# Grouping TensorE products by their number of rows in a fused image-and-text model

## The diff under test

Within a unit all parts of 128 rows now come ahead of all parts of 64 rows (`a_f1`, `a_qk`, `a_v`, `a_s`, `a_ht`, `b_v`, `c_g`); before, they came in two or more rounds, one for each pair of outputs, sample or tile. Where several outputs share a bank, only the first product into the bank has the start flag and only the last has the stop flag (not in `a_s`). In `a_s` and `a_v` neighbouring products write to partitions 0 to 63 and 64 to 127 by turns; in `a_v` they did so before as well, in `a_s` all products of one sample came ahead of those of the other. The number, the sizes and the operands of the products stay, but for the half of the rows in which some 64-row parts lie.

```diff
-            def split_product(outs, lhs, rhs, last=None):
+            def split_product(outs, lhs, rhs, last, halves=(0, 1, 0), banks=None):
+                banks = banks or list(range(len(outs)))
                 for n, out_ap in enumerate(outs):
-                    pe.matmul(out_ap, lhs(n, 0, slice(0, 128)), rhs(n, 0, slice(0, 128)), start=True, stop=False)
+                    pe.matmul(out_ap, lhs(n, 0, slice(0, 128)), rhs(n, 0, slice(0, 128)), start=banks[n] not in banks[:n],
+                              stop=False)
                 for n, out_ap in enumerate(outs):
-                    half = slice(n % 2 * 64, n % 2 * 64 + 64)
-                    m = pe.matmul(out_ap, lhs(n, 1, half), rhs(n, 1, half), start=False, stop=True)
-                if last is not None:
-                    m.then_inc(last, 1)
+                    half = slice(halves[n] * 64, halves[n] * 64 + 64)
+                    m = pe.matmul(out_ap, lhs(n, 1, half), rhs(n, 1, half), start=False,
+                                  stop=banks[n] not in banks[n + 1:])
+                m.then_inc(last, 1)
@@ a_f1
-                for first in range(2):
-                    split_product([t[:, n, first * TA:(first + 1) * TA] for n in range(3)],
-                                  lambda n, kc, r: w_tff1[r, kc, (2 * n + first) * 128:(2 * n + first + 1) * 128],
-                                  lambda n, kc, r: src[r, kc, :], fill_sem(w, ("a_f1", j)) if first else None)
+                places = ((0, 0), (1, 0), (0, 1), (1, 1), (2, 0), (2, 1))
+                split_product([t[:, bank, half * TA:(half + 1) * TA] for bank, half in places],
+                              lambda n, kc, r: w_tff1[r, kc, (2 * places[n][0] + places[n][1]) * 128:
+                                                      (2 * places[n][0] + places[n][1] + 1) * 128],
+                              lambda n, kc, r: src[r, kc, :], fill_sem(w, ("a_f1", j)), (0, 1, 0, 1, 0, 0),
+                              [bank for bank, _ in places])
@@ a_qk
-                split_product([t[:, n, 0:TA] for n in range(2)], lambda n, kc, r: w_tqkv[r, kc, n * 128:(n + 1) * 128],
-                              lambda n, kc, r: x1T[r, kc, :])
-                split_product([t[:, 0, TA:2 * TA]], lambda n, kc, r: w_tqkv[r, kc, 2 * 128:3 * 128],
-                              lambda n, kc, r: x1T[r, kc, :], fill_sem(w, ("a_qk", 0)))
+                split_product([t[:, 0, 0:TA], t[:, 1, 0:TA], t[:, 0, TA:2 * TA]],
+                              lambda n, kc, r: w_tqkv[r, kc, n * 128:(n + 1) * 128],
+                              lambda n, kc, r: x1T[r, kc, :], fill_sem(w, ("a_qk", 0)), banks=[0, 1, 0])
@@ a_v
-                for s in range(GS):
-                    tokens = slice(s * NI, (s + 1) * NI)
-                    for kc in range(2):
+                for kc in range(2):
+                    for s in range(GS):
+                        tokens = slice(s * NI, (s + 1) * NI)
                         for odd in range(2):
                             rows = slice(64 * odd, 64 * odd + 64)
                             r = rows if kc else slice(0, 128)
                             m = pe.matmul(t[rows, s * HC:(s + 1) * HC], x1T[r, kc, tokens], wv[r, kc, odd],
-                                          start=(kc == 0), stop=(kc == 1))
+                                          start=(kc == 0 and s == 0), stop=(kc == 1 and s == GS - 1))
@@ a_s
-                for half in range(2):
-                    s = 2 * t2 + half
-                    for c, (rows, heads_of) in enumerate(A_PARTS):
+                for c, (rows, heads_of) in enumerate(A_PARTS):
+                    for half in range(2):
+                        s = 2 * t2 + half
                         m = pe.matmul(t[64 * half:64 * half + NI, heads_of.start * NI:heads_of.stop * NI],
@@ a_ht
-                for tile in range(TILES_B):
-                    cols = slice(tile * 128, (tile + 1) * 128)
-                    pe.transpose(t[:, tile, 0:128], hv[:, 0, cols], w_ident[:, :])
-                    m = pe.transpose(t[:, tile, 128:D], hv[0:64, 1, cols], w_ident[0:64, 0:64])
+                for rows, c, to in ((slice(0, 128), 0, slice(0, 128)), (slice(0, 64), 1, slice(128, D))):
+                    for tile in range(TILES_B):
+                        m = pe.transpose(t[:, tile, to], hv[rows, c, tile * 128:(tile + 1) * 128], w_ident[rows, rows])
@@ b_v
-                for n in range(2):
-                    split_product([t[0:N, bank, n * D:(n + 1) * D] for bank in range(2)],
-                                  lambda bank, kc, r: bT[r, kc, (2 * bank + n) * N:(2 * bank + n + 1) * N],
-                                  lambda bank, kc, r: w_qkv[r, kc, 2 * D:3 * D],
-                                  fill_sem(w, ("b_v", 0)) if n else None)
+                split_product([t[0:N, s % 2, s // 2 * D:(s // 2 + 1) * D] for s in range(GS)],
+                              lambda s, kc, r: bT[r, kc, (s % 2 * 2 + s // 2) * N:(s % 2 * 2 + s // 2 + 1) * N],
+                              lambda s, kc, r: w_qkv[r, kc, 2 * D:3 * D], fill_sem(w, ("b_v", 0)), (0, 1, 0, 1),
+                              [0, 1, 0, 1])
@@ c_g
-                for s in range(GS):
-                    split_product([t[0:N, s * k14:(s + 1) * k14]], lambda n, kc, r: cT[r, kc, s * N:(s + 1) * N],
-                                  lambda n, kc, r: w_cgate[r, kc, :], fill_sem(w, ("c_g", 0)) if s == GS - 1 else None)
+                split_product([t[0:N, s * k14:(s + 1) * k14] for s in range(GS)],
+                              lambda s, kc, r: cT[r, kc, s * N:(s + 1) * N],
+                              lambda s, kc, r: w_cgate[r, kc, :], fill_sem(w, ("c_g", 0)), (0,) * GS, [0] * GS)
```

## The program it belongs to

```python
# D = 192; tokenizer: 64 tokens of each of 16 images, 12 heads of 16
def ff(y):
    return gelu(y @ ff1_w + ff1_b) @ ff2_w + ff2_b
def sparse_attn(y):
    q, k, v = split(y @ qkv_w + qkv_b)                     # v in a_v, q and k in a_qk
    scores = einsum('bwqhd,bwkhd->bwhqk', q, k) * dh**-.5  # a_s
    o = einsum('bwhqk,bwkhd->bwqhd', softmax(scores), v)
    return o @ proj_w + proj_b
x = sparse_attn(ff(x)) + identity                          # ff1 in a_f1.0
x = ff(x) + x                                              # ff1 in a_f1.1
h = concatenate([x, txt])                                  # 96 tokens a sample; turned in a_ht
# second block: gated convolution (a_in, a_out), attention with 12 heads of 16 (b_*, v in b_v), feed-forward
# third block: attention with 12 heads of 64 and gates (c_*, the gates' product in c_g)
```

## Where the time went without the edit

| what | value |
| --- | --- |
| time, median of 3 runs | 715.99 us (715.19 to 716.35) |
| the profiled execution: its time, its span | 717.95 us, 716.2 us |
| TensorE matmuls busy | 624.8 us, 87% of the span |
| TensorE weight loads busy | 415.7 us, 58% |
| VectorE busy | 432.9 us, 60% |
| ScalarE busy | 295.5 us, 41% |
| GpSimd busy | 59.2 us, 8% |
| chain that ended last | TensorE 75%, VectorE 12%, ScalarE 7%, issue 4% |
| of it line 678 (`a_s`), line 664 (`a_v`) | 5% and 2% |
| 60 to 160 us: TensorE busy, granted clock | 80.39 us, 0.77 |
| 300 to 400 us: TensorE busy, granted clock | 94.69 us, 1.00 |

### Its profile

The page is one execution under the profiler, slowest core; times in us unless marked ns, Lnnn a source line. Parts: engine busy times, 40 slices in busy tenths (PEclk is TensorE's granted clock), DMA queues, the critical chain, the costliest instruction groups (busy, mean ns, idle before and its releaser), DMA issues.

```text
span 716.2 us, 10672 instructions
## 1 busy us (share of the span) xinstructions
PE 624.8 (87%) x4163; PEld 415.7 (58%) x4163; DVE 432.9 (60%) x875; ACT 295.5 (41%) x394; POOL 59.2 (8%) x56
## 2 busy tenths in 40 slices
PE   3779876989899989999998898999997989999796
PEld 2535545635656765557667565566674564766465
DVE  2112656426546586658684775667783877783984
ACT  0112221532335354357372453546453444552563
POOL 0011000011020103200000112100101010000000
PEclk9875688976999999999999999999999878999999
DMA  4596000100000000001000000000000000000000
GB/s 123 154 218 191 1 6 6 40 0 1 1 7 1 0 1 2 1 0 46 6 2 20 1 1 1 1 1 1 1 1 18 1 1 0 1 2 18 0 1 18
DMA packets 13442, 16.01 MB, mean 22 GB/s; under 512 B 6683, under 2 KB 10958, under 8 KB 13006
## 3 DMA queue, kind: packets, MB, share of 16 engines
q1 hardware_dynamic: 11790, 14.12, 7.6%
q10 hardware_dynamic: 1600, 1.18, 0.5%
HBM read 14.11 MB, written 1.18 MB: 21 GB/s over the span
## 4 chain that ended last, share of the span: by engine, by line
PE 75%; DVE 12%; ACT 7%; issue 4%; SPq 1%; POOL 1%; DMA 0%; ACTq 0%; DVEq 0%; POOLq 0%
PE ps L519 18%; PE ps L522 12%; PE ps L794 8%; PE ps L678 5%; PE ps L849 4%; DVE smax L1439 3%; PE ps L618 3%; DVE pr L1441 3%; PE ps L580 2%; PE ps L839 2%; PE ps L946 2%; PE ps L965 2%; PE ps L923 2%; PE ps L664 2%; PE ps L633 2%
## 5 line engine op out<-in xcount | busy, mean ns | idle before, releaser
L1439 DVE TENSOR_REDUCE smax<-ps 96x12 f32<-96x1152 f32 x32 | 43.2, 1351 | 32.8 <-PE ps L839 24.4
L519 PE MATMUL ps<-w_cqkv,cT 128*128 128x512 f32 (+1 forms) x136 | 59.7, 569 | 0.9 <-ACT squares L1154 0.5
L1124 ACT ACTIVATE pT<-ps 96x1152 f32<-96x1152 f32 x32 | 36.0, 1125 | 43.5 <-PE ps L849 43.3
L1118 ACT ACTIVATE pr<-pr 96x1152 f32<-96x1152 f32 x32 | 37.1, 1159 | 25.6 <-DVE pr L1441 25.5
L1449 DVE TENSOR_REDUCE psum<-pr 96x12 f32<-96x1152 f32 x32 | 42.9, 1341 | 2.1 <-ACT pr L1118 2.0
L1441 DVE TENSOR_TENSOR pr<-ps,smax 96x1152 f32<-96x1152 f32 x32 | 43.3, 1354 | 1.1
L849 PE MATMUL ps<-w_ident,pr 96*96 96x96 f32 x384 | 38.6, 251 | 5.7 <-DVE pr L1461 3.0
L849 PEld LDWEIGHTS ps<-w_ident,pr 96*96 96x96 f32 x384 | 33.5, 129 | 14.9 <-issue 10.9
L678 PE MATMUL ps<-a_wide,attn 128*64 128x512 f32 (+1 forms) x64 | 34.9, 661 | 4.0 <-POOL a_wide L1660 3.1
L522 PE MATMUL ps<-w_cqkv,cT 64*128 64x512 f32 (+1 forms) x136 | 38.0, 575 | 0.0
L519 PEld LDWEIGHTS ps<-w_cqkv,cT 128*128 128x128 f32 (+1 forms) x136 | 22.8, 182 | 24.3 <-issue 21.4
(11 more groups left out here) (244 smaller groups left out, 1292.4 us busy)
## 6 DMA issues: line engine op xcount, KB each, us to landing
x_in<-in_xT SPq DMA_DIRECT2D x3, 768.0 KB, 4.7
b_kB<-in_cqkv SPq DMA_DIRECT2D x1, 1152.0 KB
out<-out_rows ACTq DMA_DIRECT2D x4, 288.0 KB, 2.4
w_cqkv<-in_cqkv SPq DMA_DIRECT2D x2, 567.0 KB
w_cqkv<-in_cqkv SPq DMA_DIRECT2D x1, 864.0 KB
x_in<-in_xT SPq DMA_DIRECT2D x3, 256.0 KB, 4.1
w_patch<-in_patchT SPq DMA_DIRECT2D x3, 192.0 KB, 3.5
w_tff<-in_tok_ff SPq DMA_DIRECT2D x1, 576.0 KB, 6.6
```

The source lines that it names most:

```text
L519: pe.matmul(out_ap, lhs(n, 0, slice(0, 128)), rhs(n, 0, slice(0, 128)), start=True, stop=False)
L1118: act.activation(pr[:, s % 2, :], pr[:, s % 2, :], ACT.Exp, scale=head ** -0.5)\
L1124: act.activation(pT[:, :, :].rearrange("p (b h) t -> p b (h t)", b=3), t[0:N, :, 0:4 * N], ACT.Copy)\
L1439: dve.tensor_reduce(mx, t, AX.X, ALU.max).then_inc(S[stage + "_max"], 1)
```

## A guess before measuring

TensorE, busy 87% of the span, was taken to bound the kernel. Scores (about 14 us) and saved row changes made together about 30 us of TensorE, about 22 us counted on after waits and idle time: 694 us, range 685 to 704.

## On the chip

New time over old: 0.963, so faster.

The kernel with the change takes 690.33 us (median of 4 runs, 689.77 to 690.41), the kernel before 716.17 us beside it (4 runs, 715.19 to 719.32): 25.8 us less, a ratio of 0.963 (95% interval 0.960 to 0.966). The forecast was 694 us, in a range of 685 to 704.

The account below looks back on a forecast made before the run.

Parts of the forecast that it names:

- The scores' price, side by side: Tokenizer's scores: alternating halves cut each of eight units from 3.15 to about 1.65 us, 12 us in all.
- units at the lower clock: Scores units running at the lower clock: they raise the scores' saving from 12 to about 14 us.
- The changes between 128 and 64 rows: Units of mixed row numbers on TensorE: each change between 128 and 64 rows costs 0.2 us, so fewer changes save time.
- The values unit: Tokenizer's values: six changes fewer cut each unit's 2.51 us by 1.1 us, four times, 4.4 us.
- the gates' product: Gates: six changes fewer, four times, save 4 us; a 0.27 us part of 14 columns is almost all change.
- The transposes: Transposes: fewer changes between 128 and 64 rows save 2 us over the kernel.
- The sum on TensorE: All units together: the scores' order and the saved changes take about 30 us off TensorE.
- How much reaches the end: Whole kernel: of about 30 us saved on TensorE, about 22 us shorten the kernel, to 694 us.
- the step of the prediction that names the wait: Fixed order of the kernel: some of the saving turns into waits for VectorE (12% of the chain) and idle time.
- The strongest way to a loss: Freed time becomes idle, the granted clock falls in more stretches, kernel ends at 721 us; chance of slower 0.04.

## Afterwards

### Why the prediction was right

The main cause of the gain is the order of the tokenizer's scores. In a loop step the four products of a unit (512 and 256 columns, for each of two samples) took 3.15 us one after another and take 1.6 us now, because neighbours with the same number of rows that write to different halves of the partitions stream side by side. With this part of the change alone the kernel took 700.6 us against 713.9. Carried to the full clock (with 0.37 us of span for each microsecond at 1.2 GHz, a line fitted to 25 runs of the kernel before) that is 13.3 us less, against 22.2 us for the whole change. In a loop step with the same single fall of the clock, this part saves 3.3 of the 5.3 us that the whole change saves.

**The scores' price, side by side.** The prediction took it from a serial and an alternating row of the same kernel: a scores unit would fall from 3.15 to 1.65 us. It fell to 1.6 us. At 1.2 GHz the first unit fell from 5.85 to 2.95 us; the prediction allowed only 2 us in all for units at the lower clock, and with the new order of the scores only in the loop, the stretch that holds the first two units was 5.4 us longer at the same clock of 0.81 (96.97 against 91.60 us). The condition is narrower than "different halves": with the order 128 rows low, 64 rows high, 64 rows low, 128 rows high (low and high for partitions 0 to 63 and 64 to 127) the unit took 2.58 us. The Trainium skill, "TensorEngine Tiling (Array Packing)", section "Key Properties", says that changing the tiling mode, and not just the tile, drains the engine; by that rule a 128-row and a 64-row product never share the array, and the 2.58 us agree.

**The changes between 128 and 64 rows.** The prediction priced one at 0.2 us. That held for products of 256 columns: the tokenizer's feed-forward unit fell from 5.07 to 4.68 us with two changes fewer. It was the mis-sized term for narrower products. The values unit was to fall by 1.1 us with six changes fewer and fell by 0.89 (2.58 to 1.69 us), 0.15 us a change; the gates' product was to fall by 1.0 us and fell by 0.59 (2.07 to 1.48 us), 0.1 us a change. The prediction had read a product of 14 columns (two records), 0.27 us, as almost all change; but four such products in a row with no change among them still took 0.70 us, so that one costs about 0.17 us by itself. The transposes went the other way: 0.5 us a unit was forecast and 0.58 measured. All changes together were put at 16.6 us and are worth 14.3.

**The sum on TensorE.** At the full clock the units give 8 × 1.55 for the scores, 8 × 0.39 for the feed-forward, 4 × 0.89 for the values, 4 × 0.59 for the gates, 4 × 0.58 for the transposes, 4 × 0.39 for queries and keys and 4 × 0.35 for the second block's values: 26.7 us, of which the scores are 12.4. The forecast was 30, and the profiled busy time fell by 29.8 us; that these two meet is in part luck, since the busy time also holds what the clock gave (0.926 before, 0.933 after).

**How much reaches the end.** The prediction counted on 22 of 30 us, by judgement; the other 8 were to go into waits for VectorE. Carried to the full clock the whole change gives 22.2 us, so most of the 26.7 us arrive: the scores' 12.4 us in full (13.3 measured alone), and of the other 14.3 us 8.6. The agreement of 22 with 22.2 is in part luck: the changes were put 2.3 us too high and the waits 3.5 us too high. The measured 25.8 us hold the clock's share as well. Where the rest goes is seen in a loop step, whose units save 6.7 us. Between the profiled executions it got 4.3 us shorter. Another 1.0 us went to a fall of the clock that an execution with the old order and one opening and one closing product per bank had as well (154.5 us against 153.5 without the fall); against that one the step is 5.3 us shorter. The timeline of all engines before, around the values and the first scores unit of a loop step, with the masks that GpSimd makes for the scores:

```profile
425.76 2.88 POOL L1660 TENSOR_TENSOR a_wide<-attn,w_mask 128x1024 f32<-128x1024 f32 x2 [26.98 <-ACT attn L1016]
426.59 2.58 PE L664 MATMUL ps<-w_tqkv,attn 128*64 128x96 f32 x32
429.63 1.64 PE L678 MATMUL ps<-a_wide,attn 128*64 128x512 f32 x4 [0.46 <-issue]
```

and after:

```profile
402.70 2.89 POOL L1662 TENSOR_TENSOR a_wide<-attn,w_mask 128x1024 f32<-128x1024 f32 x2 [26.97 <-ACT attn L1018]
403.53 1.69 PE L668 MATMUL ps<-w_tqkv,attn 128*64 128x96 f32 x32
406.58 1.66 PE L682 MATMUL ps<-a_wide,attn 128*64 128x512 f32 x8 [1.35 <-POOL a_wide L1662]
```

The values unit is 0.89 us shorter, yet the scores start 3.05 us after it started, as before (3.04 us): in both kernels they start 0.99 us behind the end of GpSimd's masks, and 1.35 us of waiting stand where 0.46 us stood. From the patch embedding to the scores both kernels take 38.9 us, though their units have 2 us less to do after the change. The other microsecond went to the clock, which fell behind a wait in the feed-forward unit there: 39.9 us is what the same stretch of a loop step takes in the old order with the same fall. So the step of the prediction that names the wait was half wrong. TensorE's waits for GpSimd's masks grew most, from 3.1 to 6.0 us over the kernel; those for VectorE's softmax (line 1441 before, 1443 after) grew from 4.9 to 5.7 us.

**The clock.** The strongest way to a loss was that freed time lowers the clock. The mean clock did not fall, 0.926 and 0.933 in the profiled executions. That gave 0.37 × (106 − 92) = 5 us of the 27.6 us between them, an amount that also separates executions of one kernel. But the order may touch the clock. With every part of the change but the scores the clock was 0.955 to 0.963 in three runs of four, and with the new scores only in the loop 0.950 to 0.953 in all four; with the new order in the first two sections as well it was 0.933 to 0.938. The kernel that keeps the old order in these two sections was no slower than the one with the whole change (689.8 us against 690.3), though by the carried spans the new order is worth 7.8 us there. Four runs a kernel and one trace of each show this; how much of it the order brings about, and why, stays open.

**The flags.** One opening and one closing product per bank, with the old order, changed nothing: ratio 1.0003 (0.996 to 1.0045).

### What to carry to other kernels

Look in the profile for runs of products that use half of the array and write to the same half: two rows of the same kernel, one serial and one alternating, price the better order to within 0.1 us a unit. Put neighbours with the same number of rows and different halves together, and count the changes of row number in a unit; at the full clock one was worth 0.2 us between products of 256 columns, 0.15 us between those of 96 and 0.1 us between those of 14. A unit that runs at 1.2 GHz gains about twice as much from the better order. Compare one stretch of two kernels only between traces in which the clock fell at the same places. Before adding up such savings, see which engine feeds the next unit: a saving ahead of a product that already waits, or nearly does, for another engine is worth nothing.

### What the runs showed of the hardware

The granted clock moved the result more than several parts of the change. The kernel before took from 708.3 to 718.8 us in 25 runs, with mean clocks of 0.944 to 0.928. A fall can come behind a wait of TensorE. The timeline of the kernel after, and windows of 1 us behind it (TensorE's busy time is the first number, the clock the one after POOL's):

```profile
143.89 0.85 PE L693 MATMUL ps<-w_ident,attn 128*128 128x128 f32 x6 [2.20 <-ACT attn L1036]
```

```profile
144.00:145.00 1.00, 1.00 (x12) 0.83 (x13) 0.93 (x3) 0.23 (x1) 0.00 (x0) 1.00 0.00 0
145.00:146.00 1.00, 1.00 (x12) 0.55 (x6) 0.77 (x1) 0.58 (x1) 0.00 (x0) 0.72 0.00 0
146.00:147.00 1.00, 1.00 (x7) 0.89 (x7) 0.78 (x1) 0.00 (x0) 0.00 (x0) 0.50 0.08 16
```

TensorE waited 2.20 us for ScalarE, worked again for about 1.5 us at 2.4 GHz, and then the clock went to 1.2 GHz while the engine was fully busy. The wait alone does not settle it. In the first loop step of the kernel before, and in that of the kernel with the old order and one opening and one closing product per bank, TensorE waits 1.99 us at the same place and then does the same three feed-forward products (six records). Before:

```profile
253.12 1.56 PE L519 MATMUL ps<-x0T,w_tff 128*128 128x256 f32 x6 [1.99 <-DVE pr L1441]
```

With one opening and one closing product per bank:

```profile
246.93 2.93 PE L519 MATMUL ps<-x0T,w_tff 128*128 128x256 f32 x6 [1.99 <-DVE pr L1444]
```

In one execution the clock stayed, in the other it fell, and the step was 1.0 us longer. A busy engine does not bring it back at once: in the kernel before, the stretch from 47.5 to 63.5 us had TensorE busy 15.96 of 16 us at a clock of 0.50, with two scores units and a values unit in it and hardly anything else. The Trainium skill, "TensorE: Matmul & The Clock Gate", Part 1, tells of a gate that follows how busy the engine has been, and of activity that releases the throttle. The fall behind a wait agrees with that; the 16 us at 1.2 GHz with the engine busy throughout do not, and no run here shows what ends such a stretch.
